# Attention in two key halves: bias added to x in the first halves, and the order of sums, copies, loads and tails rebuilt

## The diff under test

In the first halves GpSimd adds the bias to each tile of x once VectorE has read it, and stores the sum in DRAM (`xbo`); the second halves load x from there and no longer add the bias. In a second half `o1_load` and `add_o` of a pair move to the following pair's step. ScalarE's softmax is split into `row_sums` (first exponential) and `probs` (logarithm and second exponential), and `attend_out(.., 0)`, the copy of the first product, comes between the two; `scale_o1` comes after the first tile's softmax. VectorE's sums of blocks of the values and of the probabilities come behind the evictions of the scores, in other places of its queue; in a second half the sums of the first and the last pair move from GpSimd to VectorE, and the bn_stats of the second layernorm become a step of their own (`norm2`). The bf16 copy of the second half's keys (`xbh`) is no longer stored; at the change of half they are loaded from the f32 x again. The order at the changes of half and of batch and at the end is rebuilt on every engine, and `ffn` uses other PSUM banks for the last three pairs.

```diff
-    xbh = scratch("xbh", [B * 4 * 128, 8 * TBW], BF16)
+    xbo = scratch("xbo", [B * S, D], F32)
...
+        def ffn_bank(F, t):
+            if t == 1 and F % NP == NP - 3:
+                return 0
+            return 4 if t == 1 and F % NP >= NP - 2 else 6
+
+        def sums_on_vector(E_):
+            return E_ // NP % 2 == 0 or E_ % NP in (0, NP - 1)
...
# TensorE
-                    proj_v(ph, 0)
+                    if hf == 1:
+                        proj_v(ph, 0, 2, 8)
+                    else:
+                        proj_v(ph, 0, 0, 4)
...
                     if hf == 0:
+                        proj_v(ph + 1, 0, 0, 2)
                         attend(L)
                         continue
                     ffn(L - 2, 0)
                     ffn(L - 2, 1)
                     attend(L)
+                    if b + 1 < B:
+                        proj_q(b + 1, 0)
                     ffn(L - 1, 0)
                     ffn(L - 1, 1)
-                    if b + 1 < B:
-                        proj_q(b + 1, 0)
...
# VectorE
-                step(e.tensor_reduce(out=col(smx(t, 2)), in_=col(smx(t, 0), 2),
-                                     axis=AX, op=MAXO))
-                e.wait_ge(v_step, steps[0])
-                step(e.tensor_scalar(out=col(smx(t, 3)), in0=col(smx(t, 2)),
-                                     scalar1=col(rtc(i)), scalar2=None, op0=ADD))
+                step(e.tensor_scalar(out=col(smx(t, 3)), in0=col(smx(t, 0)),
+                                     scalar1=col(smx(t, 1)), scalar2=col(rtc(i)),
+                                     op0=MAXO, op1=ADD))
...
                         if hf == 0:
-                            if p >= 1:
-                                p_sums(G - 1)
-                            row_term(G, 0)
+                            if p >= 2:
+                                row_term(G, 0)
                             scores_out(G, 0, 0)
...
                             neg_max(G, 0)
...
+                            else:
+                                p_sums(G - 1)
+                            if p >= 2:
+                                row_term(G, 1)
                             scores_out(G, 1, 0)
...
# ScalarE, second half
-                            if p >= 1:
+                            if p >= 2:
+                                norm1(G - 2, 0)
+                            row_sums(G, 0)
+                            probs(G, 0)
+                            if p == 2:
+                                attend_out(G - 1, 0)
+                            elif p > 2:
                                 scale_o1(G - 1, 0)
                                 scale_o1(G - 1, 1)
-                            if p >= 2:
-                                norm1(G - 2, 0)
-                            softmax(G, 0)
-                            if p >= 2:
                                 scale_z(G - 2, 0)
-                            if p >= 3:
-                                norm2(G - 3, 0)
-                            if p >= 2:
                                 norm1(G - 2, 1)
-                            softmax(G, 1)
-                            if p >= 1:
+                            row_sums(G, 1)
+                            if p == 1 or p > 2:
                                 attend_out(G - 1, 0)
+                            probs(G, 1)
...
                             if p >= 2:
                                 scale_z(G - 2, 1)
                             if p >= 3:
+                                norm2(G - 3, 0)
+                            if p == 1 or p > 2:
+                                attend_out(G - 1, 1)
+                            if p >= 3:
                                 norm2(G - 3, 1)
-                            if p >= 1:
-                                attend_out(G - 1, 1)
...
# GpSimd
             def xh_load(b, k):
-                r = (4 * b + k) * 128
-                e.dma_start(out=XC[k].rearrange("p c t -> p (c t)"),
-                            in_=xbh[r:r + 128, :]).then_inc(xh_ld[k], 16)
+                c = k + 4
+                e.dma_start(out=XC[k], in_=xf[b * D:(b + 1) * D,
+                                              c * TBW:(c + 1) * TBW].rearrange(
+                                "(c p) t -> p c t", p=128)).then_inc(xh_ld[k], 16)
...
-                e.dma_start(out=xs[t][:], in_=xt[row:row + 128, :]).then_inc(xs_ld[t], 16)
+                src = xt if G // NP % 2 == 0 else xbo
+                e.dma_start(out=xs[t][:], in_=src[row:row + 128, :]).then_inc(xs_ld[t], 16)
...
+            def xs_bias(G, t):
+                I = 2 * (h0_pairs(G) - 1) + t
+                row = ((G // NP // 2) * NST + 2 * (G % NP) + t) * 128
+                e.wait_ge(rt_dv, I + 1)
+                e.wait_ge(bo_dv, 2)
+                e.tensor_tensor(out=xs[t][:], in0=xs[t][:], in1=bob[:],
+                                op=ADD).then_inc(xb_po, 1)
+                e.wait_ge(xb_po, I + 1)
+                e.dma_start(out=xbo[row:row + 128, :], in_=xs[t][:]
+                            ).then_inc(xbo_st[t], 16)
+
             def residual(G, t):
...
                 e.wait_ge(xs_ld[t], 16 * (G + 1))
-                e.tensor_tensor(out=xs[t][:], in0=xs[t][:], in1=bob[:],
-                                op=ADD).then_inc(xb_po, 1)
-                e.wait_ge(xb_po, I + 1)
                 e.wait_ge(os_ac, I + 1)
...
                         for t in range(2):
-                            e.wait_ge(rt_dv, 2 * (h0_pairs(G) - 1) + t + 1)
+                            xs_bias(G, t)
+                        for t in range(2):
+                            e.wait_ge(xbo_st[t], 16 * h0_pairs(G))
                             xs_load(G + 1, t)
...
-                o1_load(G0)
                 for G in range(G0, G0 + NP):
                     p = G - G0
+                    if p >= 2:
+                        for t in range(2):
+                            add_o(G - 2, t)
                     if p >= 1:
-                        p_sums(G - 1)
+                        o1_load(G - 1)
+                        if sums_on_vector(G - 1):
+                            ps_wait(e, G - 1, 4)
+                        else:
+                            p_sums(G - 1)
+                        if G + 1 < G0 + NP:
+                            q_load(G + 1)
                         for t in range(2):
                             residual(G - 1, t)
+                        for t in range(2):
                             e.wait_ge(xr_po, 2 * h1_index(G - 1) + t + 1)
                             xs_load(G, t)
-                        if G + 1 < G0 + NP:
-                            q_load(G + 1)
-                        o1_load(G)
-                    if p >= 2 or p == 1:
-                        for t in range(2):
-                            add_o(G - 1, t)
```

More of the change, by code:

```diff
@@ L370, in proj_v @@
                         n = ph * 16 + j
+                        if not lo <= t4 * 2 + h < hi:
+                            continue
                         if hf == 0:
@@ L483, in ffn @@
                     e.wait_ge(wq_dv, 8)
+                elif F % NP == NP - 3 and t == 1:
+                    e.wait_ge(s_ev, 4 * (F + 3))
+                elif F % NP == NP - 2 and t == 1:
+                    e.wait_ge(o_dv, 5 * (F + 2))
+                    e.wait_ge(o_ac, 2 * (F + 2))
+                elif F % NP >= NP - 2:
+                    e.wait_ge(f_ev, I - 1)
                 else:
@@ L1039, in vector @@
                                 norm1(G - 2, 1)
+                            scores_out(G, 1, 1)
+                            if p == 1:
+                                p_sums(G - 1)
+                            neg_max(G, 1)
+                            if p == 0:
+                                vt_sum(ph, 1)
+                            elif p == 1:
+                                vt_sum(ph, 3)
+                            if p == 2:
+                                for k in range(4):
+                                    attend_out(G - 1, k)
                                 quant(G - 2, 0)
-                            scores_out(G, 1, 1)
-                            neg_max(G, 1)
+                                a_scale(G - 2, 1)
+                                attend_out(G - 1, 4)
+                                quant(G - 2, 1)
+                                continue
                             if p >= 2:
+                                quant(G - 2, 0)
                                 a_scale(G - 2, 1)
+                            if p >= 1:
+                                attend_out(G - 1, 0)
                             if p >= 3:
@@ L1172, in scalar, with row_sums @@
                              func=AF.Identity, bias=0.0, scale=1.0).then_inc(foldv_ev, 1)
-                if n == 7:
+                if n == 3:
                     w_abs(4)
                     w_abs(5)
[L1176 to L1180, removed]
+                elif n == 11:
+                    w_abs(6)
```

(21 more changed lines are left out.)

262 lines of the change are left out of this document (153 added, 109 removed).

## The computation

```python
def _layernorm(x, axis=-1, eps=1e-5):
    m = jnp.mean(x, axis=axis, keepdims=True)
    v = jnp.var(x, axis=axis, keepdims=True)
    return (x - m) / jnp.sqrt(v + eps)
...
    # x: (16, 4096, 1024) f32; W1..W4, weight: (1024, 1024) f32
    def _L0_attn_ref(x, W1, b1, W2, b2, W3, b3, W4, b4):
        Q = x @ W1 + b1
        K = x @ W2 + b2
        V = x @ W3 + b3
        scale = 1.0 / math.sqrt(D_MODEL)
        scores = jnp.einsum('bse,bte->bst', Q, K) * scale
        attn = jax.nn.softmax(scores, axis=-1)
        out = jnp.einsum('bst,bte->bse', attn, V)
        return out @ W4 + b4
    def _L0_ffn_ref(x, weight):
        w_scale = jnp.mean(jnp.abs(weight)) + EPS
        u = weight / w_scale
        w_quant = u + jax.lax.stop_gradient(jnp.clip(jnp.round(u), -1.0, 1.0) - u)
        a_scale = jnp.max(jnp.abs(x), axis=-1, keepdims=True) + EPS
        z = jnp.clip(x / a_scale * 127.0, -128.0, 127.0)
        a_quant = z + jax.lax.stop_gradient(jnp.round(z) - z)
        y = jnp.einsum('bsi,oi->bso', a_quant, w_quant)
        y = y * (w_scale * a_scale / 127.0)
        return y
    x = _layernorm(x + _L0_attn_ref(x, ...), axis=-1)
    x = _layernorm(x + _L0_ffn_ref(x, L0_ffn_weight), axis=-1)
```

## Where the time went without the edit

| what | value |
|---|---|
| median of 3 runs | 2976.61 us (2974.38 to 3034.92) |
| the profiled execution: time, span of its slowest core | 2983.39 us, 2981.8 us |
| spans of the 8 cores | 2936.8 to 2981.8 us |
| TensorE (PE) busy | 2556.5 us, 86% |
| VectorE (DVE) busy | 1632.0 us, 55% |
| ScalarE (ACT) busy | 1203.5 us, 40% |
| GpSimd (POOL) busy | 906.4 us, 30% |
| `xs` + `bob` on GpSimd, 64 times | 2373 ns each |
| chain that ended last | PE 41%, DVE 21%, DMA 15%, issue 11%, ACT 6% |

### One profiled run, no edit

How to read it: one execution, slowest core, us unless ns; L and a number is a source line. 1 busy time by engine, 2 the same in 40 slices (tenths; PEclk the granted TensorE clock), 3 DMA queues, 4 the chain that set the end, 5 groups by cost and what they waited for, 6 DMA issues and landing times.

```text
span 2981.8 us, 36715 instructions; the slowest of 8 cores (2936.8 to 2981.8 us)
## 1 busy us (share of the span) xinstructions
PE 2556.5 (86%) x10954; PEld 1100.8 (37%) x10954; DVE 1632.0 (55%) x2838; ACT 1203.5 (40%) x1867; POOL 906.4 (30%) x586
## 2 busy tenths in 40 slices
PE   7788899998978887988669989999999798898875
PEld 3333343443433333333224433444433333333332
DVE  2636545454446666666546534454435456766665
ACT  0132333333255555555422232423223455555563
POOL 2000000000065556655610000000002655665553
PEclk9999999999989999999889978998889788999998
DMA  9943455546134554455594254444442454445543
GB/s 172 206 158 96 110 123 130 121 128 170 48 85 107 141 142 107 115 132 134 128 160 158 68 100 122 118 130 117 113 124 53 96 135 124 121 110 141 142 104 87
DMA packets 437026, 363.67 MB, mean 122 GB/s; under 512 B 345056, under 2 KB 379872, under 8 KB 434272
## 3 DMA queue, kind: packets, MB, share of 16 engines
q1 hardware_dynamic: 377200, 191.43, 27.3%
q0 software_dynamic: 59488, 167.79, 22.6%
q10 hardware_dynamic: 144, 2.10, 0.2%
HBM read 206.06 MB, written 96.47 MB: 101 GB/s over the span
## 4 chain that ended last, share of the span: by engine, by line
PE 41%; DVE 21%; DMA 15%; issue 11%; ACT 6%; SPq 3%; POOL 1%; DVEq 1%; another core or an unknown queue 0%; ACTq 0%; POOLq 0%
PE ps L498 15%; PE ps L474 11%; DMA xr<-o1h 5%; PE ps L305 4%; DMA PT<-Pb 4%; PE ps L387 4%; PE ps L400 3%; DMA out<-xr 3%; DVE xr L954 2%; DVE stats L920 2%; DVE scor L833 2%; DVE zq L938 2%; DMA aqT<-aqb 2%; SPq L1589 2%; DVE junk L842 1%
## 5 line engine op out<-in xcount | busy, mean ns | idle before, releaser
L474 PE MATMUL ps<-xc,qtt 128*128 128x512 bf16 x4096 | 966.4, 397 | 106.9 <-DVE scor L833 80.0
L474 PEld LDWEIGHTS ps<-xc,qtt 128*128 128x128 bf16 x4096 | 412.5, 101 | 647.5 <-issue 280.9
L1185 ACT ACTIVATE Pb<-scor,stats 128x2048 bf16<-128x2048 f32 x128 | 255.8, 1999 | 691.1 <-DVE stats L859 524.7
L833 DVE TENSOR_SCALAR_CACHE_REDUCE scor<-ps 128x1024 f32<-128x1024 f32 x256 | 310.3, 1223 | 257.6 <-PE ps L474 256.9
L498 PE MATMUL ps<-VP,PT 128*128 128x512 bf16 x1024 | 297.4, 443 | 147.7 <-ACT O L1214 140.9
L1409 POOL DMA_DIRECT2D xs<-xt x128 | 72.2, 564 | 764.7 <-DVE junk L842 681.1
L498 PE MATMUL ps<-VTm,PS 128*128 128x512 bf16 x1024 | 253.3, 400 | 43.2 <-DVE scor L833 34.6
L488 PE MATMUL ps<-wqT,aqT 128*128 128x512 fp8e4 x1024 | 244.7, 395 | 48.1 <-DVE xr L954 29.3
L1204 ACT ACTIVATE Pb<-scor,stats 128x2048 bf16<-128x2048 f32 x128 | 256.3, 2002 | 12.1 <-ACT stats L1201 0.4
L498 PE MATMUL ps<-VP,PS 128*128 128x512 bf16 x1024 | 255.4, 406 | 5.9 <-DVE O L885 5.1
L1401 POOL DMA_DIRECT2D qtt<-qts x64 | 58.4, 912 | 588.6 <-DVE VP L801 227.4
(11 more groups left out here) (173 smaller groups left out, 3111.1 us busy)
## 6 DMA issues: line engine op xcount, KB each, us to landing
xs<-xt POOLq DMA_DIRECT2D x128, 512.0 KB, 4.3
qtt<-qts POOLq DMA_DIRECT2D x64, 512.0 KB, 5.9
o1h<-O SPq DMA_DIRECT2D x32, 1024.0 KB, 4.4
xr<-o1h POOLq DMA_DIRECT2D x32, 1024.0 KB, 6.5
out<-xr SPq DMA_DIRECT2D x64, 512.0 KB, 3.4
qts<-VP SPq DMA_DIRECT2D x32, 512.0 KB, 3.5
x<-xf POOLq DMA_DIRECT2D x8, 1024.0 KB, 27.4
xc<-xf POOLq DMA_DIRECT2D x8, 1024.0 KB, 56.8
```

Of the source, the lines that this page charges most:

```text
L474: mm = e.matmul(ps[:, j, :], qtt[(G + 1) % 2][:, c, t * 128:(t + 1) * 128], XC[j][:, c, :], start=(c == 0), stop=(c == 7))
L833: e.tensor_scalar(out=scor[:, t, jp * 1024:(jp + 1) * 1024], in0=ps[:, 2 * jp:2 * jp + 2, :], scalar1=1.0, scalar2=NEG_BIG, op0=MUL, op1=MAXO,
L1185: e.activation(out=Pb[:, t, :], in_=scor[:, t, :], func=AF.Exp, scale=INV32, bias=col(smx(t, 4)), accum_out=col(smx(t, 5))).then_inc(e1_ac, 1)
```

## Timing with the edit

The kernel now needs 12.4% less time.

The changed kernel takes 2608.65 us in the median of 4 runs against 3005.77 us for the kernel before, measured in the same series; the ratio is 0.8764, 95% interval 0.8737 to 0.8790. Some executions, of several of the kernels here, ran with a lower granted clock on a die and took longer; the medians contain them, the ratios and their intervals leave them out. The profiled execution took 2606.02 us, the span of its slowest core is 2604.1 us against 2981.8 us before.

What follows compares the result with a forecast made beforehand. Second halves were taken as bound by a ring of store, load and scaling, and afterwards by TensorE at about 37 us a pair. Sum: 2977 - 130 - 25 + 15, about 2837 us, range 2775 to 2915.

Steps and rivals of the forecast that it cites:

- the first halves, where TensorE is the limit already: First halves: TensorE already sets the pace, so stores and reloads of x with bias there cost time, within 15 us back.
- 130 us for the second halves: Second halves: TensorE becomes the limit at about 37 us a pair, saving 4.5 us for some 29 pairs, 130 us.
- this ring: Second halves: store of finished tile (3.3 us), load into its buffer (6.1 us), then ScalarE's scaling; pairs 41.6 us apart.
- ring and copy: Second halves: store-load-scaling lap, ScalarE standing 11 to 12 us per pair, and TensorE standing 5.4 us for ScalarE's copy.
- The bias: Second halves: taking the bias add, 2.37 us a tile, off GpSimd was counted among the steps towards the 130 us gain.
- The give-back: First halves' stores and reloads of x with bias, and the f32 reload at the change of half: 15 us lost.
- The rival: First halves: new traffic delays transposes 4 to 5 us on 32 pairs, near 2985 us; chances 0.14 within 2%, 0.06 slower.
- Setup, change of batch and tail, 25 us: Rebuilt change of batch, setup without its bf16 stores, and the tail: may together give 25 us.

## Review

### Why the prediction was wrong

Forecast were 2837 us (2775 to 2915), faster; measured were 2608.65 us, a ratio of 0.8764. The direction was right, the gain was over two and a half times the 140 us forecast. The spans of the slowest cores differ by 378 us. Of these 100 us lie in the first halves, where a loss of 15 us had been set; some 223 us in the pairs of the second halves (7.7 us for the 29 pairs of the forecast, an estimate), where 130 us had been set; and the remaining 55 us in the setup, the ends of the second halves and the projections, where 25 us had been set.

**Main cause.** The kernel before lost its time in the order of its in-order queues, in both halves, and the change mended the order. With the orders alone changed, and bias, key reload, setup and the rebuilt changes of half and batch left as they were, the kernel took 2616.41 us, a ratio of 0.8824 (0.8792 to 0.8856): 11.8 of the 12.4 per cent that the change gained. Of that, moving four block sums of VectorE behind the evictions of the scores (the copies out of the accumulators that TensorE waits for) in the first halves gave a ratio of 0.9646 alone; the rest is the second halves.

**The step that failed in kind: "the first halves, where TensorE is the limit already".** The sum had nothing to gain there and 15 us to lose. TensorE was busy 91 to 98% of the stretches inside those halves, but the missing part was not noise and the busy part was no floor. In the first half of batch 0 it waited 44.8 us, 2 to 3 us in a pair and once 10.13 us at the start, for an eviction which stood in VectorE's queue behind sums that themselves waited for a transpose; and matmuls behind the longer of these waits were slower. With the sums moved alone, the waits of that half were 2.3 us, TensorE's busy time went from 488.34 to 470.31 us, and the whole kernel from 2963.44 to 2850.26 us. The line was the first among the costliest groups of the page, 80.0 us in all for TensorE's scores waiting for that eviction, and it was passed over.

**The mis-sized term: 130 us for the second halves.** A pair was put at 37 us: the 34.2 us that TensorE had been busy, and 2 to 3 us of gaps. It came to 33.9 us, of which TensorE was busy 33.2 us (195.89 of 200 us). About 2 us of the difference are gaps that did not remain, 1 us is busy time that shrank, as the granted clock went from 0.92 to 1.00: a part of the 34.2 us had been matmuls at the lower of the two levels, 1.2 GHz, right after a wait. In the kernel before, eight matmuls behind a wait and eight later ones:

```profile
1021.14 3.47 PE L498 MATMUL ps<-VP,PT 128*128 128x512 bf16 x8 [5.41 <-ACT O L1214]
...
1027.90 1.89 PE L498 MATMUL ps<-VTm,PT 128*128 128x512 bf16 x8
```

The same stands in the run in which only the load of a buffer came one pair later, with its scaling and last addition: eight matmuls behind a wait of 4.44 us took 3.57 us at a granted clock of 0.50, eight others 1.89 us at 1.00. The Trainium skill, "TensorE: Matmul & The Clock Gate", section "The HAM clock gate", says that the default state is throttled and activity releases the throttle; that run's trace agrees, 3.57 against 1.89 us. Such a gap therefore cost its length and some matmuls at half speed behind it, and a busy time read in a stretch with gaps was no floor.

**The limits named were right, but one was left out.** Store, load and scaling of a buffer followed each other, as forecast, and put back into the changed kernel they cost 156 us (2764.7 us in one run). But three limits of nearly the same length lay one behind the other. With this ring mended alone a pair went only from 41.6 to 39.7 us (ratio 0.9769), because TensorE's wait for ScalarE's copy of the first product was next; with the copy moved between the two exponentials of the softmax alone hardly anything came (0.9960), because the ring hid it; with both 37.6 us (0.9568), more than the sum; and 34.4 us only when the second tile's softmax and VectorE's evictions of the products were moved ahead too. The forecast had ring and copy, and did not name the third, though the changed order was in the diff. That the forecast 37 us lie close to the 37.6 us of ring and copy is luck, as the parts differ: TensorE was busy some 32.5 us of that pair (172.87 of 200 us) and stood still for some 5 us, so it was not the limit yet.

**The bias: counted as part of the gain, worth nothing.** With the bias add back in the second halves the changed kernel took 2601.2 us, ratio 0.8767 (0.8730 to 0.8803). GpSimd had slack once the ring was open (busy 153.49 of 200 us with the add); the store and reload of x cost 17 and 10 us in the first halves, and the second halves with their ends got back 6 and 9 us.

**The give-back was in the right place and too small.** With the orders alone the first halves took 482.3 and 482.2 us, with the whole change 508.7 and 501.4 us, 46 us more (35 us in the medians of the eight cores), where 15 us had been set. It stands at the start of a half (9.7 us of waiting for sums in batch 0) and at its end. At the change of half, where the keys are loaded from f32, TensorE waited 22.3 and 20.3 us in one piece, for sums that waited for the last pair's transposes: one of them stands in the chain with 22.20 us where the kernel before had 4.64 us. With the bias add put back, and the f32 keys kept, the first halves still took 491.6 and 491.7 us, 9 us each more than with the orders alone, where the keys came in bf16; whether keeping the bf16 copy alone would win these back was not tried. The rival, that the new traffic delays the transposes on every pair and eats the whole gain, did not come: inside a first half, from 540 to 566 us, TensorE was busy 26.00 of 26.00 us, and the waits stood at the start and behind the last pair.

**Setup, change of batch and tail, 25 us.** The setup alone was 22 us shorter on the slowest cores (7 to 25 us on single cores), and the second halves with their ends were 18 and 16 us shorter in the full change than with the orders alone, of which half a microsecond a pair makes some 8 us each (an estimate from 34.4 and 33.9 us). That is some 40 us: the term was right in sign and too small. No run separates its parts.

### What to carry to other kernels

On an in-order queue, ask of every instruction that waits for a slow thing (a transpose, a load) what stands behind it, and whether another engine needs that: such a place cost 42 us of waits and 18 us of slower matmuls in a first half of 541 us here and was mended by moving one call. When a stage has several waits of similar length, removing one shows the next and not the sum, so a single edit that gives little (0.9960) may be necessary all the same; count the laps one by one, and the floor at the clock that the engine has without gaps. Work moved off an engine with slack brought nothing here: with the bias add moved back the ratio was 0.8767 against 0.8764.

### What the runs showed of the hardware

The granted clock of TensorE rose when its long gaps went, and the sum of the gaps alone does not tell it. From 1000 to 1200 us it was 0.92 in the kernel before, with TensorE busy 164.37 us and waits of up to 5.4 us; 0.99 with a buffer's load one pair later and ScalarE's copy between the exponentials (172.87 us, waits of up to 2.2 us); 0.96 with the second tile's softmax moved ahead as well (187.61 us, waits of up to 3.1 us); and 1.00 with all orders changed (193.25 us, waits of up to 1.6 us).

On the slowest core of the kernel before, part of a first half ran at a granted clock of 0.81, without long gaps. From 1764 to 1796 us cores 6 and 7 had 0.81, while cores 4 and 5 of the same die had 1.00 and 0.95. Two windows of core 7 before (length, busy time and count of TensorE, its weight loads, VectorE, ScalarE and GpSimd, granted clock, DMA share, GB/s):

```profile
537.00:565.00 28.00, 25.83 (x121) 11.55 (x120) 14.75 (x29) 10.26 (x12) 1.97 (x3) 1.00 0.51 132
1764.00:1796.00 32.00, 31.61 (x120) 12.88 (x120) 14.41 (x28) 10.27 (x12) 1.97 (x3) 0.81 0.45 115
```

Some 120 matmuls took 25.83 and 31.61 us. A clock of 0.81 is neither of the two levels, 1.2 and 2.4 GHz. The Trainium skill, "TensorE: Matmul & The Clock Gate", section "Seeing it yourself", tells of a limit at 13/16 of the clock for a whole die once three of its cores run dense matmuls. The 0.81 fits the figure; that the whole die goes down does not fit cores 4 and 5 here, nor this profile of the changed kernel, whose eight cores ran denser matmuls at mean clocks of 0.969 to 0.974. What set off the 0.81 stays open.

The DMA transposes took longer beside the f32 key loads than beside bf16 ones. In the change of half of batch 0, the chain of the changed kernel beside the f32 loads:

```profile
667.56 5.88 SPq L1708
673.63 22.20 DMA PT<-Pb
```

and of the kernel before, whose loads read half the bytes, in bf16:

```profile
737.62 3.42 SPq L1589
741.23 4.64 DMA PT<-Pb
```

The issues of the same stretches (count, KB each, median us from issue to landing), after (655 to 700 us) and before (715 to 750 us):

```profile
xc<-xf POOLq DMA_DIRECT2D x3, 1024.0 KB, 17.9
...
PT<-Pb SPq DMA_TRANSPOSE x4, 19.3
```

```profile
xc<-xbh POOLq DMA_DIRECT2D x4, 1024.0 KB, 7.1
...
PT<-Pb SPq DMA_TRANSPOSE x4, 8.2
```

The stores of x with bias also ran in the first of these stretches. With them left out and the f32 keys kept TensorE still waited 14.3 and 15.3 us in one piece there, in the two batches; with the orders alone, and bf16 keys, 7.7 and 5.7 us. No run changed the key loads alone, so how much of the 22.20 us is theirs is not shown.
